# Weight storage for 26 experts instead of 18, another order of prologue and tail, and the slot rows loaded by ScalarE's queue, in a Flamingo block with 64 routed experts

## What was changed

It does these things at once. Storage: x, the attention weights, the fill and zero sources and the attention temporaries are put into one tile, `front`, and four more pairs of experts' weights are laid over it once it is free, so that 13 pairs (26 experts) are held. A pair's weights are one DRAM block of 128 partitions, loaded in three DMAs cut by partitions; the ring of nine pairs is zero-padded by POOL and the four others by DVE. Prologue: the layer norm statistics of batches 2 to 7 and their root come later; the last turn of the attention pipeline is written out with shared-expert matmuls between its steps; the shared expert has three sets of banks instead of two; the transposition of `ow` comes after all upward matmuls of the shared expert; the first expert waits for less. Loop: from the ninth expert on, rows are loaded by ScalarE's queue, and refills of weights follow another schedule. Tail: the last eight experts go to the accumulators in another order, the accumulators are read as 3, 2, 1, 0 (before 2, 3, 0, 1), and DVE adds accumulator 1 in whole and then goes part by part.

```diff
-WRING = 18
-WLOADS = WRING // LOAD
+
+PAIR_GU = LOAD * KD * GU
+PAIR_D = LOAD * D
+BLOCK = PAIR_GU + 2 * PAIR_D
+BLOCKS = 9
+ANNEX = 4
+WLOADS = BLOCKS + ANNEX
...
+ZEROS_AT = FILL_ROWS * ROW
+X_AT = ZEROS_AT + 4 * D
+W4_AT = X_AT + B * D
+ATT_AT = W4_AT + 4 * KD * D
+FRONT_END = ATT_AT + 16 * D
+ANNEX_AT = (0, X_AT, X_AT + BLOCK, X_AT + 2 * BLOCK)
+
+
+LAST_ACCS = (0, 1, 2, 0, 1, 0, 1, 0)
+LAST_READ = 0
+READ_ORDER = (3, 2, 1)
+
+
 def acc_of(e):
 
-    return e % NACC if e < E - 4 else e % 2
+    return e % NACC if e < E - len(LAST_ACCS) else LAST_ACCS[e - E + len(LAST_ACCS)]
...
-    return [i + WLOADS for i in range(PAIRS - WLOADS) if i + i * 5 // (PAIRS - WLOADS - 1) == m]
+    return [i + WLOADS for i in range(PAIRS - WLOADS) if i + i // REFILL_STEP == m]
...
+        front = sb("front", [P, FRONT_END])
+        fill = front[:, 0:ZEROS_AT].rearrange("p (r c) -> p r c", c=ROW)
+        zeros = front[:, ZEROS_AT:X_AT]
+        x_sb = front[:, X_AT:W4_AT].rearrange("p (b d) -> p b d", d=D)
+        w4_sb = front[:, W4_AT:ATT_AT].rearrange("p (n k d) -> p n k d", n=4, k=KD)
...
+        w_ring = sb("w_ring", [P, BLOCKS, BLOCK])
+
+        def w_block(q):
+            return w_ring[:, q, :] if q < BLOCKS else front[:, ANNEX_AT[q - BLOCKS]:ANNEX_AT[q - BLOCKS] + BLOCK]
...
+            return ((4, 0), (1, 2), (3, 5))[b % SH_SETS] if b < SH_EARLY else ((6, 7), (0, 1))[b % 2]
...
             def load_weights(n):
                 q = n % WLOADS
-                to = slice(q * LOAD, (q + 1) * LOAD)
-                sp.dma_start(gu_ring[:, to, :, :].rearrange("p e k c -> p (e k c)"), w_gu[n]).then_inc(w_in[q], 16)
-                sp.dma_start(d_main[:, to, :].rearrange("m e d -> m (e d)"), w_d[n, 0:MAIN, :]).then_inc(w_in[q], 16)
-                sp.dma_start(d_rem[0:REM, to, :].rearrange("m e d -> m (e d)"), w_d[n, MAIN:M, :]).then_inc(w_in[q], 16)
-
-            def load_rows(e):
-                q = e % XRING // LOAD
-                sp.dma_start(xr[:, q * LOAD:(q + 1) * LOAD, :],
-                             slot_rows[e * CAP:(e + LOAD) * CAP, :].rearrange("(e c) w -> c e w", c=CAP)
...
-            for n in range(4, WLOADS):
+            for n in range(4, BLOCKS):
                 load_weights(n)
 
 
             sp.wait_ge(slots_empty, 32)
+            sp.wait_ge(accs_empty, 16 * NACC)
+            load_weights(BLOCKS)
+            sp.wait_ge(x1_ready, B)
+            for n in range(BLOCKS + 1, WLOADS):
+                load_weights(n)
+
+
             sp.wait_ge(x95_ready, 1)
             sp.dma_start(slot_rows.rearrange("(e c) w -> e c w", c=CAP)[:, CAP - 1, 0:D], x95[:, :]).then_inc(x95_stored, 16)
             sp.wait_ge(slots_written, 16 * TOP_K * B)
             sp.wait_ge(x95_stored, 16)
             for e in range(0, XRING, LOAD):
-                load_rows(e)
+                load_rows(sp, e)
 
             for m in range(PAIRS):
-                if m + XLOADS < PAIRS:
-                    sp.wait_ge(tok_ready, (m + 1) * LOAD)
-                    load_rows((m + XLOADS) * LOAD)
                 for n in refills(m):
                     sp.wait_ge(y_ps, (m + 1) * LOAD)
                     load_weights(n)
 
-            for k in (2, 3, 0):
+            for k in READ_ORDER:
...
+            g.memset(w_ring[REM:REM_PAD, :, PAIR_GU + PAIR_D:BLOCK], 0.0).then_inc(pads_ready, 1)
+            pool.wait_ge(pads_ready, 3)
...
-                if b == 1:
-                    pe.wait_ge(e_ready, B)
+
+            def shared_rest(b):
...
-            for t in range(-1, B + 1):
+            for t in range(-1, B):
...
             pe.wait_ge(sh_in, 48)
             shared_up(0)
+            turn_x2(B - 2)
+            turn_probs(B - 1)
+            positions(B - 3)
+            logits(B - 2)
+            attend(B - 1)
+            pe.wait_ge(k_ready, B)
+            shared_rest(0)
+            attended(B - 1)
+            pe.wait_ge(v_ready, B)
+            shared_up(1)
+            pe.wait_ge(p_ready, B)
+            shared_rest(1)
             turn_x2(B - 1)
             positions(B - 2)
             logits(B - 1)
-            shared_up(1)
+            pe.wait_ge(oT_ready, B)
+            shared_up(2)
+            pe.wait_ge(x1_ready, B)
+            shared_rest(2)
             positions(B - 1)
             shared_down(0)
 
-            def wait_banks(b):
-                pe.wait_ge(sh_h, 2 * (b - 2) + 2)
-                pe.wait_ge(ysh_ready, b - 1)
+            def shared_next(b):
+                pe.wait_ge(ysh_ready, b - SH_SETS + 1)
+                shared_up(b)
+                shared_rest(b)
...
             pe.wait_ge(later_ready, 1)
+            pe.wait_ge(e_ready, B)
             mm(ps_later, ones[:, :], later[:, :, :], start=True, stop=True).then_inc(later_ps, 1)
-            wait_banks(2)
-            shared_up(2)
+            shared_next(3)
             pe.wait_ge(pick_ready, 1)
+            pe.wait_ge(over_ready, B)
             for b in range(B):
                 ins = mm(ps_x95, pick[:, b, :], rows[:, b, 0:D], start=(b == 0), stop=(b == B - 1))
             ins.then_inc(x95_ps, 1)
             shared_down(1)
-            wait_banks(3)
-            shared_up(3)
+            shared_next(4)
             shared_down(2)
-            wait_banks(4)
-            shared_up(4)
+            shared_next(5)
+            shared_down(3)
             pe.wait_ge(ow_ready, B)
+            pe.wait_ge(x95_ready, 1)
             for b in range(B):
                 ins = nc.tensor.transpose(ps_owT(b // 4)[:, (b % 4) * P:(b % 4 + 1) * P], ow[:, b, :], ident[:, :])
             ins.then_inc(owT_ps, 1)
-            shared_down(3)
-            wait_banks(5)
-            shared_up(5)
             shared_down(4)
             shared_down(5)
 
-            pe.wait_ge(pads_ready, 4)
+            pe.wait_ge(pads_ready, 3)
...
+            pe.wait_ge(owT_ready, 2)
             for b in range(SH_EARLY, B):
                 shared_up(b)
+                shared_rest(b)
             pe.wait_ge(y_ready, E)
+            shared_down(SH_EARLY, ps_ov(SH_EARLY))
             for n in range(STORES):
                 pe.wait_ge(r_stored[n], 16 * (E // YRING))
             for b in range(B):
-                late = b >= SH_EARLY
-                if late:
-                    shared_down(b, ps_ov(b))
-                ins = mm(ps_ov(b), owT[:, b * P:(b + 1) * P], r_sb[:, :], start=not late, stop=True)
+                if b == B - 1:
+                    shared_down(B - 1, ps_ov(B - 1))
+                ins = mm(ps_ov(b), owT[:, b * P:(b + 1) * P], r_sb[:, :], start=(b < SH_EARLY), stop=True)
...
-                if t == 0:
+                if t == 1:
...
+                    if e % LOAD == LOAD - 1 and e + XRING < E:
+                        act.wait_ge(tok_ready, e + 1)
+                        load_rows(act, e + 1 + XRING - LOAD)
...
-            dve.wait_ge(x_rest, 16)
-            ln1_stats(FIRST, B)
-            ln1_shift(FIRST, B)
...
+                if t == B + 1:
+                    dve.wait_ge(carry_ready, B + 1)
+                    V.tensor_tensor(later[:, :, :], carry[:, B:B + 1, :].to_broadcast([P, B, E]), carry[:, 1:B + 1, :],
+                                    ALU.subtract).then_inc(later_ready, 1)
+                    shared_h(0)
                 each(t - 2, rank)
                 each(t - 1, logit_max)
                 each(t, score_sum)
-                if t < 2:
-                    half = slice(t * WRING // 2, (t + 1) * WRING // 2)
-                    V.memset(d_rem[REM:REM_PAD, half, :], 0.0).then_inc(pads_ready, 1)
+                if t == 0:
+                    dve.wait_ge(x_rest, 16)
+                    ln1_stats(FIRST, B)
+                    ln1_shift(FIRST, B)
...
-            shared_h(0)
-            V.tensor_tensor(later[:, :, :], carry[:, B:B + 1, :].to_broadcast([P, B, E]), carry[:, 1:B + 1, :],
-                            ALU.subtract).then_inc(later_ready, 1)
+            shared_add(0)
             shared_h(1)
-            shared_add(0)
             dve.wait_ge(later_ps, 1)
             dve.wait_ge(last_ready, B)
             dve.wait_ge(s_ps, B)
@@ -958,15 +1023,21 @@
                                    op0=ALU.is_equal, op1=ALU.mult).then_inc(pick_ready, 1)
             shared_h(2)
             shared_add(1)
+            shared_h(3)
+            shared_add(2)
             dve.wait_ge(over_ready, B)
             for b in range(B):
                 V.scalar_tensor_tensor(out=ow[:, b, :], in0=over[:, b, :], scalar=wscale[:, b:b + 1], in1=ex[:, b, :],
                                        op0=ALU.mult, op1=ALU.mult).then_inc(ow_ready, 1)
-            shared_h(3)
-            for b in range(2, SH_EARLY):
-                shared_add(b)
-                if b + 2 < SH_EARLY:
-                    shared_h(b + 2)
+            shared_h(4)
+            dve.wait_ge(slots_empty, 32)
+            dve.wait_ge(accs_empty, 16 * NACC)
+            for q in range(BLOCKS, WLOADS):
```

(169 more changed lines are left out.)

14 lines of the change are left out of this document (4 added, 10 removed).

## The program it belongs to

```python
q, k, v = ...                                   # from layernorm(x); k and v are appended to ctx
x = x + tanh(g_xattn) * (softmax(q k^T / 16) v) wo^T
h = layernorm(x).reshape(1024, 256)
scores = softmax(h @ gate.T)                    # 64 experts, the best 3 of 8 groups, then top 6
pos = running count of each chosen expert - 1
slot = expert * 96 + minimum(pos, 95)           # the last writer of slot 95 wins
buf = zeros(64 * 96, 256).at[slot].set(h[tok])
out = silu(buf Wg^T) * (buf Wu^T) @ Wd^T        # for each of the 64 experts
y = sum over k of out[slot] * weight
shared = silu(h Sg^T) * (h Su^T) @ Sd^T
x = x + tanh(g_ffn) * (y + shared)
```

## Baseline

| what | value |
|---|---|
| measured time, median of 3 | 284.93 us (282.95 to 287.34) |
| the profiled execution's own time | 280.68 us |
| its span | 278.9 us |
| PE busy | 250.7 us (90%) |
| PEld busy | 220.1 us (79%) |
| DVE busy | 154.5 us (55%) |
| ACT busy | 96.9 us (35%) |
| POOL busy | 141.0 us (51%) |
| bytes moved by DMA | 75.15 MB |
| mean granted clock of PE | 0.985 |

### One profiled run, no edit

How to read it: one execution, slowest core, us unless ns; L and a number is a source line. 1 busy time by engine, 2 the same in 40 slices (tenths; PEclk the granted TensorE clock), 3 DMA queues, 4 the chain that set the end, 5 groups by cost and what they waited for, 6 DMA issues and landing times.

```text
span 278.9 us, 5828 instructions
## 1 busy us (share of the span) xinstructions
PE 250.7 (90%) x1871; PEld 220.1 (79%) x1871; DVE 154.5 (55%) x756; ACT 96.9 (35%) x268; POOL 141.0 (51%) x134
## 2 busy tenths in 40 slices
PE   6399799998959988999999999999999999999870
PEld 2288689997847777988888888888888888888840
DVE  5333877777773323655555555555555555552766
ACT  5245355554240120233333333333333333333100
POOL 3000047777777710266666666666666665655500
PEclk9979999999999999999999999999999999999996
DMA  6999999999999340199999999999999999967794
GB/s 197 397 417 418 325 247 318 386 401 403 338 333 333 111 123 2 35 277 309 282 255 305 290 286 244 318 292 280 264 297 283 252 271 286 282 99 193 177 297 154
DMA packets 38829, 75.15 MB, mean 269 GB/s; under 512 B 5104, under 2 KB 24950, under 8 KB 38800
## 3 DMA queue, kind: packets, MB, share of 16 engines
q1 hardware_dynamic: 29056, 62.83, 70.7%
q0 software_dynamic: 9472, 11.90, 20.4%
q10 hardware_dynamic: 272, 0.07, 0.1%
HBM read 50.82 MB, written 24.97 MB: 272 GB/s over the span
## 4 chain that ended last, share of the span: by engine, by line
PE 30%; POOL 21%; DMA 18%; issue 16%; DVE 9%; ACT 2%; POOLq 1%; SPq 1%; DVEq 0%
POOL acc L421 21%; DMA acc<-ctx_all,tok 13%; PE bank L533 4%; PE bank L438 4%; DMA x_sb<-in_x 3%; PE bank L634 3%; DMA x_sb<-acc 2%; PE bank L456 2%; PE bank L549 2%; PE bank L499 2%; PE bank L509 2%; PE bank L481 2%; PE bank L540 2%; PE bank L525 1%; PE bank L591 1%
## 5 line engine op out<-in xcount | busy, mean ns | idle before, releaser
L421 POOL DMA_INDIRECT acc<-ctx_all,tok x64 | 91.1, 1424 | 73.5 <-ACT ctx_all L784 34.3
L634 PE MATMUL bank<-xT,gu_ring 128*112 128x96 f32 (+1 forms) x768 | 89.4, 266 | 0.6 <-DVE xT L977 0.6
L634 PEld LDWEIGHTS bank<-xT,gu_ring 128*112 128x112 f32 (+1 forms) x768 | 84.0, 183 | 0.9 <-issue 0.8
L410 POOL DMA_INDIRECT slot_rows<-rows,slot x48 | 47.1, 981 | 48.3 <-issue 47.1
L990 DVE TENSOR_TENSOR h<-sg,bank 112x96 f32<-112x96 f32 x64 | 16.3, 255 | 53.9 <-ACT sg L776 48.8
L776 ACT ACTIVATE sg<-bank 112x192 f32<-112x192 f32 x64 | 21.2, 331 | 63.5 <-PE bank L634 63.5
L784 ACT ACTIVATE ctx_all<-bank,wslot 96x256 f32<-96x256 f32 x64 | 30.1, 470 | 34.2 <-PE bank L644 32.0
L643 PE MATMUL bank<-d_main,h 112*96 112x256 f32 x128 | 38.3, 380 | 0.1
L644 PE MATMUL bank<-d_rem,h 96*96 96x256 f32 x128 | 38.2, 379 | 0.0
L977 DVE COPY xT<-bank 128x192 f32<-128x192 f32 x64 | 22.9, 358 | 8.8
L644 PEld LDWEIGHTS bank<-d_rem,h 96*96 96x96 f32 x128 | 20.9, 163 | 6.9
(11 more groups left out here) (142 smaller groups left out, 316.2 us busy)
## 6 DMA issues: line engine op xcount, KB each, us to landing
gu_ring<-in_w_gu SPq DMA_DIRECT2D x32, 704.0 KB, 6.5
d_main<-in_w_d SPq DMA_DIRECT2D x32, 224.0 KB, 7.0
slot_rows<-fill SPq DMA_DIRECT2D x2, 3264.0 KB, 19.3
rows<-slot_rows SPq DMA_DIRECT2D x32, 204.0 KB, 7.2
d_rem<-in_w_d SPq DMA_DIRECT2D x32, 128.0 KB, 8.4
acc<-zeros SPq DMA_DIRECT2D x4, 1024.0 KB
acc<-ctx_all,tok POOLq DMA_INDIRECT x64, 7.0
ctxT_sb<-acc SPq DMA_DIRECT2D x1, 1024.0 KB, 6.7
```

The source lines that it names most:

```text
L410: g.indirect_dma_start(out=slot_rows, out_offset=bass.IndirectOffsetOnAxis(ap=slot[:, b, k:k + 1], axis=0), in_=rows[:, b, :], in_offset=N ...
L421: g.indirect_dma_start(out=accs[k], out_offset=bass.IndirectOffsetOnAxis(ap=tok[:, e:e + 1], axis=0), in_=y[:, e % YRING, :], in_offset=No ...
L634: ins = mm(ps_gu(e % 2)[0:m, c, :], gu_ring[:, e % WRING, k, m0:m0 + m], xT[e % 2][:, k, :], start=(k == 0), stop=(k == KD - 1))
```

## Forecast, written ahead of the run

The prediction took the expert loop as bound by PE, with the gain coming ahead of it and a slightly longer tail: 284.9 - 7.5 + 1 = 278.4. It predicted 278.5 us, 80% between 273 and 284.

## Timing with the edit

The kernel now needs 12.0% more time.

The changed kernel takes 319.32 us (median of 10 runs, 315.33 to 324.16) against 284.46 us for the kernel before, measured beside it: a ratio of 1.120, with a 95% interval from 1.114 to 1.126. The ratios and intervals of this document leave out executions in a slower state that any kernel can meet, and the medians and ranges do not. The profiled execution has a span of 317.9 us, 39.0 us more than the 278.9 of before.

What follows compares the result with a forecast made beforehand.

Steps and rivals of the forecast that it cites:

- the loop would stay as it was, with PE busy all the time: Expert loop: bound by PE, busy for all 146.4 us (2.29 us per expert); more weights on chip cannot shorten it.
- the loop would begin 7 to 8 us earlier: Ahead of the loop: first rows there at 102 to 103 us, so the loop begins 7 to 8 us earlier.
- the 5 us of filled gaps: Ahead of the loop, 60 to 95 us: PE idles 6.1 us; filling that with a third set of banks may give 5.
- 3 us of an earlier start: Prologue: without the pad memsets and with the statistics later, everything starts some 3 us earlier.
- the predicted 103 to 104: Loop start: rows at 102 to 103 us, annex weights in front of them in SP's queue; loop 7 to 8 us earlier.
- everything would start 3 us earlier, with POOL's scatters as the floor: Prologue: start some 3 us earlier; 48 scatters 1.29 us apart, last at 98.0 us, otherwise allow rows no earlier than about 101.
- ScalarE has room for the row loads: Loop: ACT can take the row loads, as only 10.51 of 30 us are busy.
- the danger named: Loop: row loads hold ScalarE's stream 0.5 us per pair, PE stalls, 14 us lost, about 292; slower by over 2%: 0.06.
- the tail would cost 1 us more: Tail, 22 us after the last product: longer whole add and overflow parts behind it, taken as +1 us.
- the 1 to 2 us given: Tail, DVE's 5.9 us after the last whole accumulator lands: whole add a third longer, overflow parts behind it, 1 to 2 more.

## Afterwards

### Why the prediction was wrong

The prediction was 278.5 us, 2% faster. The measured time is 319.3 us, 12% slower. The main cause is the way in which the weights are loaded: each pair's block is cut by partitions (0 to 63, 64 to 111, 112 to 127) instead of by columns. With that one loop turned back to column cuts, and all else as changed, the kernel took 284.8 us, a ratio of 1.018 to the kernel before in place of 1.120.

**That the loop would stay as it was, with PE busy all the time: wrong, and the step that failed.** The prediction took the loop as bound by PE and gave new storage and new loads no price there. It put the new cut of the weight loads, by the partitions that they reach, at nothing and gave no reason. The trace of before had the warning. Its DMA share was 1.07 of 16 engines in mid loop, so there was no room for a slower load, although PE never waited. After the change SP's queue moved 14.0 GB/s per busy engine (its bytes over the time of its packets on the 16 DMA engines) instead of 18.8. All traffic fell from 289 to 208 GB/s from 160 to 190 us, and the loop grew from 145.3 to 170.7 us: 16.9 us of waits for slot rows, and slower matmuls after long waits. After PE had stood for 4.7 us waiting for rows, the next twelve matmuls took 2.55 us instead of 1.40, at a granted clock of 0.50; PE's busy time in the whole run rose from 250.7 to 259.9 us.

- It is the cut by partitions and not the length of a row. With column cuts SP's queue moved 19.7 GB/s per busy engine. One DMA of all 128 partitions with rows of 9.7 KB and 15% more bytes moved 21.3 GB/s per busy engine, and the kernel took 281.4 us. The partition cut with rows of at most 5.6 KB moved 14.5 GB/s, and the kernel took 307.0 us.
- The Trainium skill, in SBUF — State Buffer, section "Door 1: The DMA port swizzle", states that partitions 0 to 63 reach only 8 of 16 ports of SBUF and 64 to 127 the other 8, so that in the limit of large transfers a DMA into one half has half the bandwidth. The runs agree in direction: 14.0 to 14.5 GB/s per busy engine against 18.8 to 21.3, a loss of a quarter to a third and not of half. They do not show the ports themselves.
- In DMA: Bandwidth & Descriptors, section "Rules for kernel authors", the Trainium skill says of two transfers to disjoint partition halves that they serialize, and advises one transfer of 128 partitions. The run with one DMA of 128 partitions is in line with it.

**That the loop would begin 7 to 8 us earlier: wrong, it began 10.1 us later (121.65 against 111.55 us).** PE did finish the shared expert 3 us earlier, at 107.2 us, so the new order did something, if less than the 5 us of filled gaps and 3 us of an earlier start that were given. But the first rows may be read only after the small write of the slot-95 rows has landed. That write now stands in SP's queue behind four new weight blocks, and landed after 24.5 us where it took 2.0. The prediction had the new weights in front of the row loads and gave them a us or two, so this term was mis-sized by about 20. It goes with the rate of the loads: the write landed at 117.6 us with the partition cut, at 106.8 with the column cut, and at about 101 with one DMA of 128 partitions, and the first upward matmul came at 121.65, 110.85 and 105.68 us. Only the last is near the predicted 103 to 104. (Two traces of kernels with the same prologue differed by 2.5 us in this start, 111.55 and 114.01 us, so a us or two in it says little.) With the column cut, then, PE waited 4.0 us for the first rows, began the loop only 0.7 us earlier than before, and took 148.3 us for it against 145.3; its granted clock was 0.54 from 108 to 113 us and 0.62 from 113 to 116, where the kernel before has 1.00. That is why undoing the main cause gives back nearly all of the loss and leaves no gain.

**That everything would start 3 us earlier, with POOL's scatters as the floor: half right.** The first scatter came 6.1 us earlier, but the last at 98.0 us in both kernels, where the prediction counted on rows earlier by the 3 us. PE caught up with the load of the context rows, which lands at 34.3 us (25.8 us after its issue, where it took 23.8), and waited 4.8 us for it; and POOL waited 8.1 us in all for slots, against 1.2 before.

**That ScalarE has room for the row loads: nearly right, and the danger named was small.** The prediction's way to a slower result was a loss of 14 us through ScalarE's in-order stream. Put alone into the kernel before, the row loads on ScalarE's queue gave 285.5 us, a ratio of 1.016 [1.004, 1.028], with some 3 us more in the loop. Taken back to SP's queue in the changed kernel they left it at 318.5 us. With one DMA of 128 partitions and the rows on ScalarE's queue the loop took 148.8 us: PE waited 2.6 us for rows, at a granted clock of 1.00 in each window from 130 to 250 us. So more than half of the 5.9 us that this kernel had won ahead of the loop was lost in it. The result is slower for another reason than the one that was named.

**That the tail would cost 1 us more: too little with the partition cut, where it was 3.5.** DVE's part, from the landing of the last whole accumulator to its last instruction, went from 5.9 to 8.0 us, just above the 1 to 2 us given. The rest is that this accumulator landed 15.1 us after the last down product instead of 13.6. With one DMA of 128 partitions it landed after 11.5 us, and the tail was 22.1 us, as before.

What stays open: why long rows cost 12.3 us more than short ones under the cut (319.3 against 307.0 us), when they cost nothing in loads of 128 partitions. The two kernels also differ in the number of DMAs for a pair, three and six, and no run parts the two. How the loss divides between the range 0 to 63 and the range of only 16 partitions was not tried either. Nor is it shown why the cut costs less ahead of the loop (356 GB/s in all from 60 to 80 us, against 366 before) than in it. A cut of the block by partitions is also a cut by stretches of DRAM, and no run parts these two. That the write of the slot-95 rows, sent ahead of the new weights, would bring the loop forward was not tried.

### What to carry to other kernels

Cut a load by columns and keep its 128 partitions; if the shapes differ between parts, one DMA with zero padding was cheaper here than an exact cut by partitions (281.4 against 319.3 us, with 15% more weight bytes). Of the three parts of the exact column cut (284.8 us) only the smallest, 128 of 1,056 KB, lies in partitions 0 to 63. When the DMA share is near 1 beside a busy PE, the loop is one slower load away from being bound by DMA, so work out bytes over packet time for each queue before saying that a change of loads is free. Before filling an idle stretch of a queue with bulk, look for the small transfer behind it on which the next stage waits: here a 64 KB write went from 2.0 to 24.5 us.

### What the runs showed of the hardware

- A DMA share near 1 says little about bytes: with a share of 1.07 the engines moved 289 GB/s before, and with 1.04 they moved 208 GB/s after, from 160 to 190 us.
- The slow loads reached the other queues. The row loads on ScalarE's queue moved 14.5 GB/s per busy engine beside the partition cut and 19.1 beside the column cut, from 130 to 160 us, though they were the same loads. The additions issued by POOL landed after 8.0 us in the median instead of 7.0, and POOL's waits for them rose from 11.4 to 39.7 us, since the kernel lets each accumulator take one addition at a time.
- Rows of 9.7 KB over 128 partitions gave 420 GB/s from 60 to 80 us, where the kernel before had 366 in the same window.
